# Norms and table stages between the passes of a four-layer graph network cut into pieces, with two edits in its sorting stage

**Profile.** How to read it: one execution, slowest core, us unless ns; L and a number is a source line. 1 busy time by engine, 2 the same in 40 slices (tenths; PEclk the granted TensorE clock), 3 DMA queues, 4 the chain that set the end, 5 groups by cost and what they waited for, 6 DMA issues and landing times. The chain is left out here.

```text
span 9388.0 us, 161882 instructions
## 1 busy us (share of the span) xinstructions
PE 6103.1 (65%) x45916; PEld 4857.9 (52%) x45917; DVE 5005.9 (53%) x12633; ACT 3103.4 (33%) x7593; POOL 3926.9 (42%) x3719
## 2 busy tenths in 40 slices
PE   2222226555467875888888558777784787777766
PEld 1111113544456874566666446665663566666566
DVE  7333435765566775333333446656665666665622
ACT  1000001555566764333333322322222222322211
POOL 2666651555500000555555135555552455555400
PEclk9999998766688997899999777888886888888788
DMA  4111123222232332344444323333343333333545
GB/s 155 42 43 42 43 74 107 74 84 89 85 122 106 134 135 67 112 114 115 115 115 111 43 75 87 93 88 88 90 90 53 82 88 91 93 90 87 69 177 183
DMA packets 663063, 880.67 MB, mean 94 GB/s; under 512 B 304971, under 2 KB 487546, under 8 KB 643960
## 3 DMA queue, kind: packets, MB, share of 16 engines
q1 hardware_dynamic: 553320, 674.25, 22.2%
q0 software_dynamic: 109568, 204.13, 11.3%
HBM read 645.04 MB, written 232.98 MB: 94 GB/s over the span
## 5 line engine op out<-in xcount | busy, mean ns | idle before, releaser
L986 POOL DMA_INDIRECT rows<-source_table_heads,idxb x1760 | 1724.8, 980 | 1919.4 <-PE ps_acc L1897 845.8
L986 POOL DMA_INDIRECT rows<-source_table,idxb x880 | 842.8, 958 | 1765.2 <-ACT idxb L1006 1113.8
L1775 DVE TENSOR_REDUCE gtop<-ps_top 128x2 f32<-128x1024 f32 x880 | 1040.1, 1220 | 539.6 <-PE ps_top L1888 260.7
L361 POOL DMA_INDIRECT records<-recb,idxb x784 | 772.9, 986 | 464.3 <-issue 454.0
L783 PE MATMUL ps_cells<-hot 128*128 128x128 bf16 x4608 | 546.3, 269 | 496.3 <-issue 275.8
L783 PEld LDWEIGHTS ps_cells<-hot 128*128 128x128 bf16 x4608 | 425.3, 123 | 543.9 <-issue 537.5
L1853 PE MATMUL ps_e<-ident,rows 128*128 128x128 f32 x3520 | 575.2, 313 | 191.7 <-issue 106.8
L389 PE MATMUL ps_g<-hott 64*128 64x128 bf16 x784 | 100.9, 307 | 878.7 <-ACT hott L405 774.1
L1888 PE MATMUL ps_top<-srow,sel 128*128 128x512 bf16 x1760 | 600.9, 477 | 99.4 <-ACT srow L1818 79.8
L1897 PEld LDWEIGHTS ps_acc<-val,hot 128*128 128x128 f32 x3520 | 565.8, 226 | 106.4 <-issue 55.5
L1906 PE MATMUL ps_small<-att,bent 128*128 128x4 f32 x3520 | 477.4, 259 | 191.9 <-ACT bent L1831 143.0
(11 more groups left out here) (331 smaller groups left out, 13447.6 us busy)
## 6 DMA issues: line engine op xcount, KB each, us to landing
logs<-log_counts SPq DMA_DIRECT2D x75, 1600.0 KB
hot<-target_rows SPq DMA_DIRECT2D x440, 256.0 KB
wt<-edge_weights SPq DMA_DIRECT2D x50, 1600.0 KB
target_rows<-hot SPq DMA_DIRECT2D x220, 256.0 KB
hott<-target_columns SPq DMA_DIRECT2D x440, 128.0 KB
edge_weights<-both SPq DMA_DIRECT2D x125, 320.0 KB
log_counts<-none SPq DMA_DIRECT2D x125, 320.0 KB
records<-blank SPq DMA_DIRECT2D x16, 1870.0 KB
```

What stands on the lines that cost most here:

```text
L361: g.indirect_dma_start(out=recs[:, :], out_offset=bass.IndirectOffsetOnAxis(ap=idxb[k][:, t:t + 1], axis=0), in_=recb[k][:, t, :], in_offs ...
L986: g.indirect_dma_start(out=rows[r][:, k, :], out_offset=None, in_=table, in_offset=bass.IndirectOffsetOnAxis(ap=idxb[r][:, k:k + 1], axis= ...
L1775: ve.tensor_reduce(gtop[:, 2 * half:2 * half + 2], ps_top[:, 2 * half:2 * half + 2, :], AX.X, ALU.max) \
```

**Timings so far.**

| | us |
|---|---|
| median of three runs | 9366.48 |
| lowest, highest | 9366.07, 9395.51 |
| the profiled execution | 9389.75 |
| its span, first to last instruction | 9388.0 |

**Task.**

```python
h = relu(layernorm(x)); x = x + L0(h)   # 3 x GAT: softmax over in-edges, then mean and
                                        # variance over the nodes for each feature, relu
h = relu(layernorm(x)); x = x + L1(h)   # a message network on each edge, summed by target,
                                        # an update network, layernorm * gamma + beta
h = relu(layernorm(x)); x = x + L2(h)   # 2 x GATv2, 4 heads; layernorm * g + b, elu
h = relu(layernorm(x)); x = x + L3(h)   # 2 x GCN; layernorm * g + be, relu
```

**Modification.** Counting: one segment, so one scan for each block, after all marks.

```diff
-SEG = 7
+SEG = ET // HT
+PIECE = 5
```

```diff
                     with pe.Fori(0, BATCHES // 2) as i:
-                        _, turn = nc.values_load_multi_w_load_instructions(
-                            c.turn[0:1, bass.ds(i * (2 * PB), 2 * PB)], engines=[pe.engine], min_val=0, max_val=RUN - 1,
...
                         for k in range(2):
                             n = 2 * i + k
+                            _, turn = nc.values_load_multi_w_load_instructions(
+                                c.turn[0:1, bass.ds(n * PB, PB)], engines=[pe.engine], min_val=0, max_val=RUN - 1,
+                                skip_runtime_bounds_check_because="a cell's number modulo RUN")
+                            _, until = nc.values_load_multi_w_load_instructions(
+                                c.until[0:1, bass.ds(n * (PB // 4), PB // 4)], engines=[pe.engine], min_val=1, max_val=NB * CELLS)
                             pe.wait_ge(hot_ready, n + 1)
...
-                                    pe.wait_ge(cleared, until[(k * PB + j) // 4])
+                                    pe.wait_ge(cleared, until[j // 4])
```

```diff
+        by_act = (0, 1) if plain else (0, 2, 4)
+        order = (2, 3, 4) if plain else (1, 0, 3, 2, 4)
+        part = pieces()
...
+                    def scaled(q):
+
+                        if plain:
+                            for b in range(q * PIECE, (q + 1) * PIECE):
+                                ins = ve.tensor_scalar(tmp[:, b, :], x[:, b, :], rstd[:, b:b + 1], shiftm[:, b:b + 1], ALU.mult, ALU.add)
+                            step(ins)
+                        elif q in by_act:
+                            ve.wait_ge(normed, by_act.index(q) + 1)
+                            for k, op in enumerate((ALU.mult, ALU.add)):
+                                step(ve.tensor_tensor(tmp[:, part[q], :], tmp[:, part[q], :],
+                                                      rows[:, k:k + 1, :].to_broadcast([BN, PIECE, D]), op))
+                        else:
+                            for b in range(q * PIECE, (q + 1) * PIECE):
+                                ins = ve.scalar_tensor_tensor(tmp[:, b, :], x[:, b, :], mv[:, b, 0:1], rows[:, 0, :], ALU.subtract, ALU.mult)
+                            step(ins)
+                            for b in range(q * PIECE, (q + 1) * PIECE):
+                                ins = ve.scalar_tensor_tensor(tmp[:, b, :], tmp[:, b, :], rstd[:, b:b + 1], rows[:, 1, :], ALU.mult, ALU.add)
+                            step(ins)
+
+                    def bent(k):
+
+                        at = part[order[k]]
+                        ve.wait_ge(exped, k + 1)
+                        to = out if add_to is None else tmp2
+                        ins = ve.scalar_tensor_tensor(to[:, at, :], tmp2[:, at, :], -1.0, tmp[:, at, :], ALU.add, ALU.max)
...
+                    for k, q in enumerate(order):
+                        scaled(q)
+                        at = part[q]
+                        if elu:
+                            ve.tensor_scalar(tmp2[:, at, :], tmp[:, at, :], 0.0, None, ALU.min).then_inc(pre, 1)
+                            if k > 1:
+                                bent(k - 2)
...
+                        elif relu:
+                            ve.tensor_scalar(out[:, at, :], tmp[:, at, :], 0.0, None, ALU.max)
```

```diff
+                    def round_off(n):
+
+                        if 1 <= n <= len(part):
+                            at = part[n - 1]
+                            act.wait_ge(added, n * PIECE)
+                            act.activation(hi[:, at, :], whole[:, at, :], ACT.Copy).then_inc(hi_out, 1)
+                        if 2 <= n:
+                            at = part[n - 2]
+                            act.wait_ge(left_out, n - 1)
+                            act.activation(mid[:, at, :], left[:, at, :], ACT.Copy).then_inc(mid_out, 1)
...
+                        if split is not None and b % PIECE == 2:
+                            round_off(b // PIECE)
...
+                    def take_off(n):
+
+                        if 1 <= n <= len(part):
+                            at = part[n - 1]
+                            ve.wait_ge(hi_out, n)
+                            ve.tensor_tensor(left[:, at, :], whole[:, at, :], hi[:, at, :], ALU.subtract).then_inc(left_out, 1)
+                        if 2 <= n:
+                            at = part[n - 2]
+                            ve.wait_ge(mid_out, n - 1)
+                            ve.tensor_tensor(lo[:, at, :], left[:, at, :], mid[:, at, :], ALU.subtract)
...
+                        if split is not None and b % PIECE == PIECE - 1:
+                            take_off(b // PIECE)
...
-                        sp.wait_ge(added, NB)
-                        sp.dma_start(table.rearrange("(b p) f -> p b f", p=BN), out[:, :, 0:table_cols]) \
+                        for q, at in enumerate(part):
+                            sp.wait_ge(added, (q + 1) * PIECE)
+                            sp.dma_start(table.rearrange("(b p) f -> p b f", p=BN)[:, at, :], out[:, at, 0:table_cols]) \
...
+                @block.gpsimd
+                def _(g):
+                    for tile, value in clear:
+                        g.memset(tile, value)
```

```diff
                     step(ve.reciprocal(rden[:, :], c.acc[:, :, D + 2]))
-                    step(ve.tensor_tensor(z[:, :, :], c.acc[:, :, 0:D], rden[:, :].unsqueeze(2).to_broadcast(full), ALU.mult))
                     ve.wait_ge(b_in, 16)
...
+                    for b in range(NB):
+                        ins = ve.scalar_tensor_tensor(z[:, b, :], c.acc[:, b, 0:D], rden[:, b:b + 1], bias_r[:, 0, :], ALU.mult, ALU.add)
+                        if b % PIECE == PIECE - 1:
+                            ins.then_inc(z_ready, 1)
...
+                    for at in part:
+                        ve.tensor_tensor(z[:, at, :], z[:, at, :], mean[:, :, :].to_broadcast(full), ALU.subtract).then_inc(centred, 1)
...
+                    for at in part:
+                        to = out if add_to is None else sq
+                        ve.scalar_tensor_tensor(to[:, at, :], z[:, at, :], 0.0, std[:, :, :].to_broadcast(full), ALU.max, ALU.mult).then_inc(bent, 1)
...
+                    for q, at in enumerate(part):
+                        act.wait_ge(centred, q + 1)
+                        act.activation(sq[:, at, :], z[:, at, :], ACT.Square).then_inc(squared, 1)
...
+                            if b % PIECE == 0:
+                                pe.wait_ge(ready, b // PIECE + 1)
```

More of the change, by code:

```diff
@@ L836, in _, with pieces @@
                         sp.wait_ge(logs_out[r], 16 * NB)
+def pieces():
+    return [slice(b, b + PIECE) for b in range(0, NB, PIECE)]
 def normalise(nc, c, x, out, relu=True, scale=None, shift=None, add_to=None, elu=False):
@@ L868, in _ @@
                     act.wait_ge(coef_ready, 1)
[L869 to L872, removed]
+                    for q in by_act:
+                        for b in range(q * PIECE, (q + 1) * PIECE):
+                            ins = act.activation((out if plain else tmp)[:, b, :], x[:, b, :], ACT.Relu if plain and relu else ACT.Identity,
+                                                 bias=shiftm[:, b:b + 1], scale=rstd[:, b:b + 1])
+                        ins.then_inc(normed, 1)
                     if elu:
-                        act.wait_ge(pre, 1)
-                        act.activation(tmp2[:, :, :], tmp2[:, :, :], ACT.Exp).then_inc(exped, 1)
+                        for k, q in enumerate(order):
+                            act.wait_ge(pre, k + 1)
+                            act.activation(tmp2[:, part[q], :], tmp2[:, part[q], :], ACT.Exp).then_inc(exped, 1)
                 @block.vector
@@ L917, in linear @@
+                    if elu:
+                        bent(len(order) - 2)
+                        bent(len(order) - 1)
+def linear(nc, c, terms, width, out, addend=None, func=None, table=None, table_cols=None, row_scale=None, split=None, clear=()):
     with ExitStack() as ctx:
@@ L922, in linear @@
         po = [pb(f"lin_po{k}", [BN, 512]) for k in range(2)]
-        with phase(nc, "turned", "turned_out", "summed", "added", "applied", "stored") as \
-                (turned, turned_out, summed, added, applied, stored):
+        with phase(nc, "turned", "turned_out", "summed", "added", "applied", "stored", "hi_out", "left_out", "mid_out") as \
+                (turned, turned_out, summed, added, applied, stored, hi_out, left_out, mid_out):
+            part = pieces()
+            if split is not None:
+                whole, left = out[:, :, split:split + D], c.other
+                hi, mid, lo = (c.mine[:, :, m, :] for m in range(PARTS))
             with nc.Block() as block:
@@ L950, in _ @@
                         ins.then_inc(turned_out, 1)
+                        if split is not None and b % PIECE == 2:
+                            round_off(b // PIECE)
+                    if split is not None:
```

(8 more changed lines are left out.)

91 lines of the change are left out of this document (32 added, 59 removed).

**Outcome.** Change in run time: -2.4%.

The changed kernel takes 9156.68 us (median of 8 executions, 9146.94 to 9182.53). The kernel before took 9380.51 beside it (8, 9366.07 to 9412.36). The ratio is 0.9764, with an interval of 0.9747 to 0.978: 224 us less, where the prediction had 237. The profiled execution took 9126.14 us, with a span of 9124.4, 263.6 under that of before. The other 45 lie mostly in stretches that the edit does not touch: the message pass went from 1550.3 to 1519.7, the first GATv2 pass from 1676.4 to 1664.3. In the executions of the same pass code further down, these took 1524 to 1557 and 1695 to 1716, so that part is within what varies from one execution to another.

The account below looks back on a forecast made before the run. No single engine was taken to bound the kernel, but each phase its own; -22 counting, -80 dense build, -16 and -40 norms, -28 graph norms, -51 tables sum to -237: 9153 us, 9130 as median, range 9040 to 9235.

Parts of the forecast that it names:

- Counting: Counting phase on DVE: 25 scans of 784 elements replace seven runs of 25 scans, after all marks; -22 us.
- the slope: Counting's scans: 1.77 ns an element, from 25 elements in 0.20 us and 112 in 0.354; 25 scans take 37 us.
- The dense build: PE and ACT cycle: two short pauses for one long leave ACT standing less; 34 late pairs gain 2.4 us each, -80.
- ACT's 3.93 us: Dense build, late: ACT stood 3.93 us of a 6.0 us PE pause, and would stand about 1 in each of 3.0.
- a pair pays the same 6.0: Dense build: two PE load pauses of 3.0 us replace one of 6.0; PE alone gains nothing, perhaps loses 0.2.
- Norms: Plain and scaled norms between passes: pieces shared by ACT and DVE; four plain -16 us, five scaled and ELU included -40.
- Graph norms: Three graph norms: PE's first sum 3.8 us earlier, bias taking 2.1; second sum's wait -4.8; end -1.6; together -28 us.
- Tables: Three table phases: first goes from 44.0 to 27.8 us, cuts among blocks adding 4; 17 taken for each, -51.
- No dense gain: Rival, dense build: the second pause makes ACT stand where PE is just ahead; total 9209 us, chance 0.17.
- Clock: Rival, dense build: halved pauses keep PE's clock up, so the build gains some 140 us; total 9070, chance 0.14.
- No overlap: Rival, norms and tables: waits between engines cost more than a piece, so they give half; total 9198 us, chance 0.08.
- A load that costs the same whatever it holds: Rival, dense build: a pair pays 12 us of pauses, 276 more in all; total 9485 us, slower, chance 0.04.

Follow-up runs that it names:

- turn_twice: Changed kernel with each batch's 16 turns loaded twice on PE, both loads used; dense build 1143.4 us for 1019.2.
- quarter_loads: Changed kernel with PE's loads split again, 8 turns and 2 counts ahead of every eight pairs; dense build 1040.2 us for 1019.2.
- last_twice: Changed kernel with ACT's five numbers per run of five cells loaded and bounded twice, both used; dense build 1232.6 us for 1019.2.
- clear_first: Changed kernel with graph norm's bias loaded in the table stage and ACT's clearing and logarithm ahead of its load; ratio 0.9708 to kernel before, dense build 974.6 us.
- cuts_after: Changed kernel with all cuts of a table stage after its last block; table stages 28.0, 27.7, 28.3 us for 27.2, 26.8, 27.2.
- dense_only: Kernel before with the dense build's edit of the loads alone; ratio 0.9949 to the kernel before, dense build 1018.6 us.

**Why the prediction came out as it did.**

**Counting** was mis-sized: -15.9 for -22. The failed step is the slope: 1.77 ns an element came from a scan of 25 elements, whose 0.20 us are some 0.03 more than the line through 112 and 784 elements leaves for it. The scans took 42.25 us, not 37. The wait of about 1 us at the end was named and not taken off the sum; it was 1.22. The rest stands: marks first, and no other wait. The Trainium skill ("DVE: opcode table, instruction layouts, handler registers and perf-mode slots", Datapath and trigger behaviour) has this scan at half throughput. The trace agrees, 2.09 ns for the 2.08 that the prediction worked out from it, and that estimate's gain of 17 us was the better one.

**The dense build**: the mechanism held, the sum did not, -64 for -80. The waits that the prediction wanted to shrink did so: late pairs lost 2.4 us of them (6.7 to 4.3) and middle ones 2.7, for a forecast of 2.4, in all 90 us. That the size came out from a single row, ACT's 3.93 us, has some luck in it. The failed step is that a pair pays the same 6.0 and PE alone loses at most 0.2: PE stands 12 us more behind its loads, and its matmuls take 14 us more, together 0.54 a pair. Most of the 14 is the clock: 60% of the matmuls begin at the lower of its two levels, 56% before, though the mean over the stage went from 0.68 to 0.70, since that mean counts the pauses too. That is 238 matmuls more, and the next one begins some 44 ns later behind each, an estimate of 10 us; the other 4 stay open.

`turn_twice` and `quarter_loads` fit this: a longer pause is paid in full, and shorter ones take from the waits for cells, but four cost more in sum than two. What the prediction did not see is `last_twice`'s finding: ACT's own loads and bounds, not only its copies and clearings, set the late pairs.

**Norms**: plain -17 for -16, scaled -39.6 for -40. ELU's stretch from ACT's start to the last piece was 16.7 us for a predicted 16.8.

**Graph norms** came out at -26.4 for -28, but one step was wrong by itself: the bias releases DVE 2.9 to 3.6 us after its issue, not 2.1, and PE's first sum began 2.4 to 3.1 us earlier, not 3.8. The second sum's wait fell by 4.8, as predicted. The nearest row was a small load that PE waited for; this one goes to 128 partitions, and whether that makes the difference was not tried. With the load early (three runs, `clear_first` among them) the norms are on average 3.5 to 3.9 us shorter than in the nine runs that have it in the norm.

**Tables**: -55.7 for -51. The first came as predicted, 27.2 for 27.8, with its blocks grown from 18.8 to 22.6; of the other two, which clear a second tile and land more, 17 was too little, they gained 19.3 and 19.5. That the cuts' place hardly matters (`cuts_after`) the prediction could not see, since it costed only the one order.

**Rivals.** No dense gain: refuted by `dense_only`. Clock: refuted, early pairs hardly shortened (0.2) at 0.83 for 0.76, late ones stayed at 0.64, and more matmuls than before began at the lower level. No overlap: refuted by the norms' rows. A load that costs the same whatever it holds: refuted by 0.333 us for four numbers. The floor of some 600 ns in the Trainium skill ("DMA: Bandwidth & Descriptors", Latency and other measured facts) does not hold here, as that load takes 0.333. But cost by content alone is not the whole rule either, as the last section shows.

The total, 224 for 237, is nearer than its parts: counting and dense build fell 22 us short, and the tables gave 5 more than forecast.

**What to carry to other kernels.**

Where an engine stands for its own instruction stream, splitting the stall shortens the two engines' waits for each other (by 90 us here, and by 72 more when split again), but the pieces sum to more than the whole (by 12 and 72 us), so the price of each has to be read for its very form. A profiler's row of waits by releaser can hide this; sort the waits by place. Ahead of a load to an engine's registers put the work that others wait for: the engine finishes it while its sequencer loads. A wait put first on an engine's list costs its whole length (the graph norms waited 2.5 to 3.2 us and were 3.5 to 3.9 us shorter without it), so its load belongs in the phase before.

**What had not been expected of the hardware.**

A load of numbers to registers depends on how they lie. ACT's loads of five:

```profile
L809 ACTq TENSOR_LOAD <-last x125: 540/1120/2361, 1530.8 to 2481.7; - x125
```

Sorted by the place of their first number, the loads that begin at a multiple of four take 0.54 us (median; 32 of 125), the others 1.12, whichever the remainder. Two numbers take 0.546, four in line 0.333, eight 0.592, sixteen 1.107. What makes the difference was not looked into; ACT's five numbers padded to eight, at 0.59 for 1.12, were not tried.

The message pass and the GATv2 passes, one code in all these kernels, took 1520 to 1557 and 1664 to 1717 us in the profiled executions. A part that saves 10 us has to be read from its own stage.
